# Context tiles split from the loaded tile and turned by DMA, in a gated cross-attention and mixture-of-experts layer

## What was changed

For the windows 1 to 7 (28 tiles) the context is no longer transposed on TensorE. ScalarE writes the high part of a loaded tile, still with tokens on the partitions, into `c_split`, a view of the SBUF region that holds `x_in` (the tile's `x` has been normalised by then); VectorE writes the low part beside it; two DMA transposes on SyncE's queue turn both parts into `cT`. The first tile's transposes stand ahead of the step's `x2` store in the queue, the second's behind it. The uses `("c", t)` leave the list of PSUM banks for these windows, with the waits on them; the `k` projection of `j = 2`, the loads of window `b + 2` and the first load of the experts' weights wait for the DMA transposes instead. The residual tiles, from tile 2 on, are loaded by ScalarE's queue in the middle of the step ahead of the one that uses them, instead of by SyncE's queue at the start of that step.

```diff
--- before.py
+++ after.py
@@ -66,7 +66,7 @@
         tiles = (4 * (b + 1) + 2 * (j % 2), 4 * (b + 1) + 2 * (j % 2) + 1)
         if b == B - 1:
             return [], []
-        return tuple([("x", t), ("c", t)] if j < 2 else [("v", t)] for t in tiles)
+        return tuple([("x", t)] if j < 2 else [("v", t)] for t in tiles)
 
     for g in range(steps):
         b, j = divmod(g, 4)
@@ -96,17 +96,14 @@
 
 
 
-
     steps = 4 * (1 + max(n for kind, n in uses if kind == "v") // TT)
     places, general = {}, []
     for kind, n in uses:
-        g = n + 4 if kind == "oT" else 4 * (n // TT - 1) + n % TT // 2
+        g = n + 4
         if kind == "ranks" and 4 * n + 9 < steps:
             places[kind, n] = "MX", (4 * n + 9) % 2, ("oT", 4 * n + 5)
         elif kind == "oT" and g < steps:
             places[kind, n] = "MX", g % 2, g
-        elif kind == "c" and n >= TT and n % 2 == 0:
-            places[kind, n] = "MX", 1 - g % 2, g
         else:
             places[kind, n] = "G", len(general) % 2, general[-2] if len(general) > 1 else None
             general.append((kind, n))
@@ -165,6 +162,7 @@
         slab = lambda k, n=1: tiles[:, k * KC * S:(k + n) * KC * S]
         x_in = slab(0, 2).bitcast(F32).rearrange("p (t d) -> p t d", t=TT)
         c_in = slab(2, 2).bitcast(F32).rearrange("p (t d) -> p t d", t=TT)
+        c_split = slab(0, 2).rearrange("p (t a d) -> p t a d", t=TT, a=2)
         chunks = lambda z: z.rearrange("p (c s) -> p c s", c=KC)
         xT = [(chunks(slab(4)), chunks(slab(5))), (chunks(slab(8)), chunks(slab(9)))]
         cT = [(chunks(slab(6)), chunks(slab(7))), (chunks(slab(10)), chunks(slab(11)))]
@@ -322,6 +320,8 @@
         mrow_ready = sem("max_rows_ready")
         x_ld = [sem(f"x_loaded{t}") for t in range(TT)]
         c_ld = [sem(f"ctx_loaded{t}") for t in range(TT)]
+        ctx_hi, ctx_lo = sem("ctx_hi_written"), sem("ctx_lo_written")
+        ctx_turned = sem("ctx_parts_turned")
         ln_ready = sem("ln_factors_ready")
         xn_ready = sem("xn_ready")
         chain = sem("vector_chain")
@@ -447,10 +447,7 @@
                                  mrow[TT * h:TT * h + TT, :]).then_inc(m_dma[s], 16)
 
             def load_residual(n):
-                k = n % 2
-                since(sp, x2_st[k], n // 2 * 16)
-                since(sp, xn2_ready, 2 * (n - 1))
-                sp.dma_start(X2[:, k, :], xt[n // TT, n % TT]).then_inc(x2_ld[k], 16)
+                sp.dma_start(X2[:, n, :], xt[0, n]).then_inc(x2_ld[n], 16)
 
             def load_last_residuals():
@@ -475,6 +472,15 @@
                     sp.wait_ge(filled, use["logits", n - 2] + 1)
                 for a in range(2):
                     sp.dma_start_transpose(x2T[:, k, a], row_part(n, a)).then_inc(x2_turned[k], 16)
+
+            def turn_context(n):
+
+                b, t = divmod(n, TT)
+                if b >= 2:
+                    sp.wait_ge(filled, use["k", 4 * b - 7] + 1)
+                sp.wait_ge(ctx_lo, n - TT + 1)
+                for a in range(2):
+                    sp.dma_start_transpose(cT[b % 2][a][:, :, t * P:(t + 1) * P], c_split[:, t, a]).then_inc(ctx_turned, 16)
 
             def load_piece(i):
                 n, e = PIECES[i]
@@ -545,7 +551,8 @@
                     if g == 4:
                         for k in range(2):
                             sp.wait_ge(fw_st[k], len(PIECES) // 3 * 16)
-                    load_residual(g - 4)
+                    if g < 6:
+                        load_residual(g - 4)
                 if g < STEPS - 2:
                     arrange(g)
                 if g < STEPS - 1:
@@ -560,11 +567,15 @@
                     clear_blank_rows(2 * (g - 5))
                 if g >= 5:
                     turn(g - 5)
+                if b < B - 1 and j < 2:
+                    turn_context(4 * (b + 1) + 2 * j)
                 if b:
                     store_x2(g - 4)
+                if b < B - 1 and j < 2:
+                    turn_context(4 * (b + 1) + 2 * j + 1)
                 if g == STEPS - 6:
                     sp.wait_ge(filled, use["k", g - 1] + 1)
-                    sp.wait_ge(filled, use["c", TILES - 1] + 1)
+                    sp.wait_ge(ctx_turned, (B - 1) * TT * 2 * 16)
                     for k in range(3):
                         sp.wait_ge(fw_st[k], len(PIECES) // 3 * 16)
                     load_split("u", 0)
@@ -796,6 +807,13 @@
                 for z in which:
                     hi_part((z, n), (xT if z == "x" else cT)[r][0][:, :, cols], 1.0 if z == "x" else XS)
 
+            def context_hi(n):
+
+                t = n % TT
+                act.wait_ge(xn_ready, n + 1)
+                act.wait_ge(c_ld[t], (n // TT + 1) * 16)
+                nc.scalar.activation(c_split[:, t, 0], c_in[:, t, :], ACT.Copy, scale=XS).then_inc(ctx_hi, 1)
+
             def v_hi(n):
                 act.wait_ge(filled, use["v", n] + 1)
                 nc.scalar.activation(v_view(n // TT % 2, n % TT, False),
@@ -821,8 +839,16 @@
 
             def load_tile(b, t):
 
+                act.wait_ge(ctx_turned, (b - 1) * TT * 2 * 16)
                 nc.scalar.dma_start(x_in[:, t, :], xt[b, t]).then_inc(x_ld[t], 16)
                 nc.scalar.dma_start(c_in[:, t, :], ct[b, t]).then_inc(c_ld[t], 16)
+
+            def load_residual(n):
+
+                k = n % 2
+                act.wait_ge(x2_st[k], n // 2 * 16)
+                act.wait_ge(xn2_ready, 2 * (n - 1))
+                nc.scalar.dma_start(X2[:, k, :], xt[n // TT, n % TT]).then_inc(x2_ld[k], 16)
 
             def gap_exp(w):
                 act.wait_ge(gap_ready, w + 1)
@@ -868,7 +894,7 @@
                 ahead = 4 * (b + 1) + 2 * (j % 2)
 
                 def side(n):
-                    turned_hi(n) if j < 2 else v_hi(n)
+                    turned_hi(n, "x") if j < 2 else v_hi(n)
 
                 loads = j == 2 and b < B - 2
                 exps(hd, 0, 0, 1)
@@ -894,13 +920,19 @@
                     load_tile(b + 2, 3)
                 if 5 <= g < STEPS - 1:
                     normalise2(g - 5)
+                if more and j < 2:
+                    context_hi(ahead)
                 if b == 0:
                     piece_hi(3 * j + 1)
                 exps(hd + 1, 1, 1)
+                if 5 <= g < STEPS - 1:
+                    load_residual(g - 3)
                 if b:
                     hi_part(("oT", g - 4), oT[0][:], 1.0)
                 if more:
                     side(ahead)
+                    if j < 2:
+                        context_hi(ahead + 1)
                 exps(hd + 1, 1, 2)
                 if j == 1 and b >= 2:
                     gap_exp(b - 2)
@@ -999,6 +1031,12 @@
                 for z in which:
                     hi, lo = (xT if z == "x" else cT)[r]
                     lo_part((z, n), lo[:, :, cols], hi[:, :, cols], 1.0 if z == "x" else XS)
+
+            def context_lo(n):
+                t = n % TT
+                dve.wait_ge(ctx_hi, n - TT + 1)
+                nc.vector.scalar_tensor_tensor(out=c_split[:, t, 1], in0=c_in[:, t, :], scalar=XS, in1=c_split[:, t, 0],
+                                               op0=ALU.mult, op1=ALU.subtract).then_inc(ctx_lo, 1)
 
             def v_lo(n):
                 r, t = n // TT % 2, n % TT
@@ -1271,7 +1309,7 @@
                             row_max(mxn + k, k, odd)
 
                 def side(n):
-                    turned_lo(n) if j < 2 else v_lo(n)
+                    turned_lo(n, "x") if j < 2 else v_lo(n)
 
                 maxima(0, 1, 2, 3)
                 probs_lo(hd, 0, 0)
@@ -1297,6 +1335,8 @@
                 probs_lo(hd + 1, 1, 0)
                 if b == 0:
                     piece_lo(3 * j + 1)
+                if more and j < 2:
+                    context_lo(ahead)
                 if b:
                     lo_part(("oT", g - 4), oT[1][:], oT[0][:], 1.0)
                 if j == 1 and b >= 2:
@@ -1307,6 +1347,8 @@
                     outsiders()
                 if more:
                     side(ahead)
+                    if j < 2:
+                        context_lo(ahead + 1)
                 if j == 3 and b < B - 2:
                     for t in range(TT):
                         statistics(TT * (b + 2) + t)
@@ -1401,10 +1443,8 @@
                     return G[:, k, :]
                 if name[0] == "ranks":
                     pe.wait_ge(evacuated, use[since_] + 1)
-                elif name[0] == "oT":
+                else:
                     pe.wait_ge(mx_taken, min(since_ + 2, STEPS) * 2 * TT)
-                else:
-                    pe.wait_ge(mrow_ready, since_ + 2)
                 return MX[:, k, :]
 
             def product(out_, parts, n0=0, n1=None):
@@ -1426,8 +1466,6 @@
             def token_tile(n):
                 pe.wait_ge(xn_ready, n + 1)
                 transposes(("x", n), xn[:, n % 2, :])
-                pe.wait_ge(c_ld[n % TT], (n // TT + 1) * 16)
-                transposes(("c", n), c_in[:, n % TT, :])
 
             def v_parts(n):
```

(8 more changed lines are left out.)

## What the kernel has to compute

```python
def _L0_xattn_ref(x, context, Wq, Wk, Wv, Wo, bo):
    q = (x @ Wq).reshape(B, N, NUM_HEADS, HEAD_DIM).transpose(0, 2, 1, 3)
    k = (context @ Wk).reshape(B, M, NUM_HEADS, HEAD_DIM).transpose(0, 2, 1, 3)
    v = (context @ Wv).reshape(B, M, NUM_HEADS, HEAD_DIM).transpose(0, 2, 1, 3)
    attn = jax.nn.softmax(jnp.einsum('bhnd,bhmd->bhnm', q, k) * scale, axis=-1)
    out = jnp.einsum('bhnm,bhmd->bhnd', attn, v)
    return out.transpose(0, 2, 1, 3).reshape(B, N, INNER) @ Wo + bo

def _L0_ffn_ref(x, gate_w, Wu, Wv, Wo):
    topv, topi = jax.lax.top_k(jnp.einsum('bnd,de->bne', x, gate_w), K)
    w = jax.nn.softmax(topv, axis=-1)
    s = jax.nn.silu(jnp.einsum('bnd,edr->bner', x, Wu)) * jnp.einsum('bnd,edr->bner', x, Wv)
    y_sel = jnp.take_along_axis(jnp.einsum('bner,erd->bned', s, Wo), topi[..., None], axis=2)
    return jnp.einsum('bnkd,bnk->bnd', y_sel, w)

x = x + jnp.tanh(g_xattn[0]) * _L0_xattn_ref(_layernorm(x, axis=-1), ctx_1024, ...)
x = x + jnp.tanh(g_ffn[0]) * _L0_ffn_ref(_layernorm(x, axis=-1), ...)
```

## The kernel as it stood

| | before |
|---|---|
| time, median of 3 runs | 1004.41 us (999.76 to 1004.71) |
| the profiled execution's own time | 1006.75 us |
| its span | 1005.0 us |
| TensorE matmul (PE) busy | 881.4 us, 88% |
| VectorE (DVE) busy | 689.7 us, 69% |
| ScalarE (ACT) busy | 568.6 us, 57% |
| GpSimd (POOL) busy | 528.7 us, 53% |
| chain that ended last | PE 52%, DVE 14%, DMA 11%, ACT 10%, issue 7% |

### One profiled run, no edit

How to read it: one execution, slowest core, us unless ns; L and a number is a source line. 1 busy time by engine, 2 the same in 40 slices (tenths; PEclk the granted TensorE clock), 3 DMA queues, 4 the chain that set the end, 5 groups by cost and what they waited for, 6 DMA issues and landing times.

```text
span 1005.0 us, 22868 instructions
## 1 busy us (share of the span) xinstructions
PE 881.4 (88%) x8250; PEld 537.1 (53%) x8250; DVE 689.7 (69%) x1612; ACT 568.6 (57%) x1022; POOL 528.7 (53%) x643
## 2 busy tenths in 40 slices
PE   4878999999999999999999999997671999899990
PEld 2334555555555555555555555554351787677770
DVE  5577887677787887788788778678476455354440
ACT  4366776557756655765665675565530466455550
POOL 6221344354467447446645654647655255676665
PEclk9999999999999999999999999999895899999996
DMA  7446943845544264354435433763425499999997
GB/s 268 140 151 199 296 122 97 220 106 122 163 128 105 77 190 115 77 157 144 100 86 174 116 80 72 234 204 114 147 79 192 143 189 195 184 215 208 213 171 102
DMA packets 120509, 153.21 MB, mean 152 GB/s; under 512 B 42960, under 2 KB 75728, under 8 KB 119632
## 3 DMA queue, kind: packets, MB, share of 16 engines
q1 hardware_dynamic: 96624, 101.77, 35.5%
q0 software_dynamic: 16864, 37.40, 18.6%
q10 hardware_dynamic: 6912, 12.59, 4.1%
HBM read 67.06 MB, written 56.56 MB: 123 GB/s over the span
## 4 chain that ended last, share of the span: by engine, by line
PE 52%; DVE 14%; DMA 11%; ACT 10%; issue 7%; POOL 3%; SPq 1%; POOLq 0%; ACTq 0%
PE G L1414 26%; DMA out_dram<-V,Ph 8%; PE MX L1678 4%; PE MX L1461 4%; PE ST L1475 3%; PE ST L1476 3%; PE PV L1488 2%; PE PV L1492 2%; DVE Pl L1022 2%; PE PV L1490 2%; ACT Ph L786 2%; PE G L1670 2%; POOL out_dram L750 2%; ACT P L783 2%; POOL expert_rows L657 1%
## 5 line engine op out<-in xcount | busy, mean ns | idle before, releaser
L700 POOL TENSOR_TENSOR Pl<-P,Ph 128x512 f16<-128x512 f32 x128 | 151.6, 1196 | 165.4 <-ACT Ph L786 165.1
L783 ACT ACTIVATE P<-ST 128x512 f32<-128x512 f32 x256 | 154.5, 603 | 115.9 <-PE ST L1476 110.0
L984 DVE TENSOR_REDUCE mx<-MX 128x1 f32<-128x512 f32 x256 | 168.5, 684 | 25.9 <-PE MX L1461 25.9
L786 ACT ACTIVATE Ph<-ST 128x512 f16<-128x512 f32 x256 | 155.7, 608 | 0.3
L750 POOL DMA_INDIRECT out_dram<-V,Ph x78 | 121.8, 1561 | 63.3 <-ACT V L938 44.3
L1678 PE MATMUL MX<-heads,tiles 128*128 128x256 f16 x936 | 117.9, 277 | 4.9 <-DVE heads L1359 4.3
L1488 PE MATMUL PV<-V,Ph 128*128 128x65 f16 x1024 | 112.5, 195 | 9.3 <-issue 9.2
L1488 PEld LDWEIGHTS PV<-V,Ph 128*128 128x128 f16 x1024 | 97.0, 98 | 29.6 <-issue 12.2
L1490 PE MATMUL PV<-V,Ph 128*128 128x64 f16 x1024 | 112.7, 196 | 0.0
L1492 PE MATMUL PV<-V,Pl 128*128 128x65 f16 x1024 | 112.2, 194 | 0.0
L1490 PEld LDWEIGHTS PV<-V,Ph 128*128 128x128 f16 x1024 | 96.4, 98 | 18.0 <-issue 1.0
(11 more groups left out here) (261 smaller groups left out, 1877.7 us busy)
## 6 DMA issues: line engine op xcount, KB each, us to landing
heads<-expert_rows SPq DMA_DIRECT2D x39, 516.0 KB, 5.9
heads<-q_hi SPq DMA_DIRECT2D x124, 64.0 KB, 2.5
heads<-k_hi SPq DMA_DIRECT2D x124, 64.0 KB, 2.7
second_norm<-in_x_dram SPq DMA_DIRECT2D x28, 256.0 KB, 3.4
out_dram<-second_norm SPq DMA_DIRECT2D x28, 256.0 KB, 2.4
tiles<-in_x_dram ACTq DMA_DIRECT2D x24, 256.0 KB, 3.1
tiles<-in_ctx_dram ACTq DMA_DIRECT2D x24, 256.0 KB, 4.1
expert_rows<-zero_rows SPq DMA_DIRECT2D x8, 516.0 KB, 5.5
```

Source lines behind the costliest of these rows:

```text
L700: nc.gpsimd.tensor_tensor(Pl[:, hh, c, :], P32[:, c, :], Ph[:, hh, c, :], ALU.subtract).then_inc(pl_pool, 1)
L783: nc.scalar.activation(P32[:, c, :], ST[:, c % 2, :], ACT.Exp, scale=0.125 / SC2).then_inc(p_ready, 1)
L786: nc.scalar.activation(Ph[:, hh, c, :], ST[:, c % 2, :], ACT.Exp, scale=0.125 / SC2).then_inc(ph_ready, 1)
L984: nc.vector.tensor_reduce(out=mx[:, k // TT, k % TT:k % TT + 1], in_=MX[:, (k + odd) % 2, :], axis=AXX, op=ALU.max).then_inc(mx_taken, 1)
```

## Measured

New time over old: 1.0104, so slower.

| | before | changed |
|---|---|---|
| time, median | 1004.56 us (10 runs, 999.76 to 1008.79) | 1015.05 us (10 runs, 1012.92 to 1021.09) |
| ratio | | 1.0104, 95% interval 1.0079 to 1.0128 |
| span of the profiled execution | 1005.0 us | 1013.3 us |
| start of the last attention step | 708.9 us | 721.5 us |

The change made the kernel 1.0% slower.

A forecast was written before the change was run, and what follows sets the result against it. The prediction took TensorE to bound attention and summed 12.3 + 4 - 3.5 - 1 to about 12 us less, 992 us, range 983 to 1005, with faster by over 0.5% at 0.75.

The forecast's parts named there:

- TensorE bounds attention, so what leaves it comes off the end as long as no new wait takes its place: Attention: TensorE busy 524.4 of 550 us, VectorE 428.6, ScalarE 338.6; work removed from TensorE shortens the kernel absent new waits.
- The gain of 12.3 us for the transposes: TensorE in attention: four float32 transposes removed for each of 28 tiles, 0.44 us per four, 12.3 us saved.
- 4 us for the evacuation wait: Next step's first q product no longer waits for the last x tile's evacuation: 0.3 us in 14 steps, 4 us.
- The splits, counted as no change: ScalarE and VectorE keep the same number of splits, now out of SBUF; no gain was taken there.
- The wait for the transposes, put at 3.5 us in all: k projection of j = 2: 0.5 us of waiting for DMA transposes in each of 7 windows, 3.5 us.
- 1 us for ScalarE: ScalarE stands behind the same transposes before loading the next tiles; loss put at 1 us, not all seen by TensorE.
- The other side, named at 1010 us: DMA transposes land late in SyncE's shared queue or slow VectorE, giving about 1010 us; chance of slower 0.12.
- the 2.01 us subtraction taken as the sign of it: VectorE took 2.01 us for one subtraction with a transpose pair in flight, cited for transposes possibly slowing VectorE.
- The residual loads: Residual tile loads move to another place without being on the path; no time was counted for them.

## Looking back

### Why the prediction was wrong

**The main cause.** The change takes 28 groups of transposes off TensorE, but in attention TensorE was not the only engine that held the end of the work in place. In the two steps of a window that prepare tiles (called j = 0 and j = 1), the split of the context into a high and a low part stays on ScalarE and VectorE. In a j = 1 step VectorE works without a pause for the last 7 us up to the rank counts (`ranks` in the diff), which it must read before TensorE can go on in the j = 2 step. It read them 22.66 us after the start of the j = 1 step before the change and 22.58 us after it. So of the 1.7 us that TensorE saved there, 1.6 us became a wait. The second cost stands behind the first: the DMA transposes in SyncE's queue land shortly before the k projection of j = 2 needs them, and hold up what stands behind them. Each cost hides the other. With VectorE's split cut to 8 of 512 columns the kernel still took 1018.46 us (ratio to before 1.0115); with the transposes replaced by plain copies it took 1006.94 us (0.9976, not told from 1); with both it took 997.41 us (0.9906, interval 0.9872 to 0.9940), against 1.0119 for the changed kernel on the same chip. In the three runs that leave something out the experts get other tokens, and in the last of them much of the difference lies there (4.8 of 14.1 us between the traces lie ahead of the last step). From the first attention step to the last, where the experts' tokens play no part, the traces show the same order: 658.1 us before, 670.4 and 671.1 us changed, 667.0 us with the short split, 665.4 us with plain copies, 654.2 us with both.

These two costs keep the gain away. The loss of 10.5 us comes on top: in the trace 4.8 us in the first window and 6.8 us in the six windows after it. Of these six, the one without a stretch at half clock took 86.66 us against 86.92 us before, and the five with one lost 7.1 us. In a second trace of the changed kernel two windows without such a stretch lost 2.4 and 1.7 us all the same, one behind a wait of 2.0 us for turned tiles and one behind a wait of 2.1 us for the rank counts.

**TensorE bounds attention, so what leaves it comes off the end as long as no new wait takes its place.** This is the step that failed. TensorE was busy for 524.4 of 550 us, but the wait that took the gain was an old one that grew: before the change TensorE already waited 0.5 us for the rank counts in the steps 14, 18, 22 and 26, and in those steps of the changed kernel it waited 2.1 us in all but one. With j = 1 the step became 1.7 us shorter and the j = 2 step 1.6 us longer. With j = 0, 0.88 us of transposes went and the step took 19.82 us instead of 19.75 us: the high split of the context now stands in ScalarE's queue ahead of the exponentials and of the transposed head outputs (oT), and TensorE waits 0.34 us for an exponential and 0.69 us for the low part of oT (0.26 us before). With both splits moved late in the queues a j = 0 step took 19.31 us, so this place is a third price: TensorE waited 9.3 us for exponentials between 150 and 700 us, 0.5 us before the change. No run took it away alone.

**The gain of 12.3 us for the transposes and 4 us for the evacuation wait.** That is 2.3 us a window. Where the two main costs are away, with the short split and plain copies, a window takes 85.2 to 85.4 us instead of 86.7 to 87.0 us, 1.6 us less, with the price on ScalarE still in it. The wait for the last x tile's evacuation, 0.62 us in each j = 1 step, is gone in every version.

**The splits, counted as no change.** Wrong about VectorE's time: the number of splits stayed, but the 28 context splits out of SBUF took 28.2 us, 1.01 us each, where those out of PSUM take 0.68 us. Sixteen of them began while a GpSimd operation on two operands was under way and took 1.23 to 1.30 us, each ending 0.55 or 0.56 us behind that operation. The twelve others took 0.68 us. Cut to 8 columns, the same sixteen took 0.70 to 0.76 us and ended 0.02 to 0.03 us behind GpSimd's operation, the others 0.14 to 0.16 us: the extra time is a wait for GpSimd, whatever the size of the split. VectorE's subtractions of the probabilities, also with both operands in SBUF, show the same in the kernel before: 85 that began with no such operation under way took 0.67 to 0.69 us, twelve of these while a DMA transpose was in flight, and 43 that began inside one took 0.98 us on average and up to 2.01 us. The page "SBUF — State Buffer" of the Trainium skill, in its section "Who interferes with whom", says that a VectorE instruction with two SBUF inputs contends with a GpSimd instruction that reads SBUF, and that the lock on the ports they share is exclusive. The 8-column splits that end with GpSimd's operation agree. On the way to the rank counts the slowness itself cost little: the second split and the subtraction behind it took 2.95 us together, and 2.69 us before the change. What counts there is that the split's work stayed in front of the rank counts; with 8 columns VectorE read them 21.06 us after the start of the j = 1 step.

**The wait for the transposes, put at 3.5 us in all, and 1 us for ScalarE.** Right in place and too small in effect: replacing the transposes by plain copies took the ratio from 1.010 to 0.998. A transpose of 128x512 holds SyncE's queue for 1.26 us and lands 2.5 us after its issue (medians). In the first window, four of them held the queue for 6.65 us; the load of an expert weight piece went out 6.2 us later than before, ScalarE waited 3.05 us for it, and TensorE 1.76 us for the turned tiles. That window lost 4.8 us, which the prediction did not look at: it was worked out from a middle window. With the loads put ahead of the transposes the first four steps took 93.5 us instead of 86.9 us, so that order is worse still. With plain copies and the short split they took 84.7 us, 2.6 us more than before the change; what causes this rest stays open.

**The other side, named at 1010 us.** The prediction gave late landings, or a VectorE slowed beside transposes, as the way to a slower kernel. Landings were late in the first window. VectorE was slowed, but not by transposes: the 2.01 us subtraction taken as the sign of it began inside GpSimd's two subtractions and ended 0.56 us behind them.

```profile
429.87 2.28 POOL L700 TENSOR_TENSOR Pl<-P,Ph 128x512 f16<-128x512 f32 x2
```

So the number near 1010 us came close by another way than the one that was named.

**The clock.** Not foreseen: in the changed kernel the granted clock fell to 0.5 for 3.4 us five times between 150 and 700 us. Before the change it fell there once, at 695.3 us, after TensorE had waited 3.0 us. In the changed kernel TensorE waited 2.1 us for the rank counts at the start of four steps; the clock fell just after three of these waits and stayed up after the fourth. A second trace of the same kernel has such a wait in five steps and a fall after two. A fall cost 1.5 us in a j = 2 step; in a j = 1 step it cost 1.7 us, of which the next step's shorter wait returned 1.0 us. With matmuls put into TensorE's waits for the rank counts, the exponentials and oT, one such stretch was left, and the time was 1017.62 us, ratio 1.0104, as without them; steps that met late transposes took up what the clock gave back. So most of the falls went with the waits, and how much of the 10.5 us the clock accounts for stays open. Open too is the share of each of the two main costs: they overlap, and the runs show only that taking away either alone does not bring the gain.

**The residual loads** were taken as off the path, and that held: with them back on SyncE's queue the ratio was 1.0129 (1.0100 to 1.0159), no better than the changed kernel's.

### What to carry to other kernels

Before work is taken off the busiest engine, read in the steps concerned how far behind the next engine is: here TensorE already waited 0.5 us for VectorE's read of the rank counts, which came 22.66 us after the start of the step before and 22.58 us after the change, so what TensorE gained turned into a longer wait. A short wait behind another engine in the profile before is the sign that this engine is next. Cost an instruction that changes its operands' home from PSUM to SBUF anew, by rows of the same engine with both operands in SBUF beside a busy GpSimd, and not by its old duration (1.23 to 1.30 us here instead of 0.68 us). When removing one suspected cost gives nothing, remove the rival's with it before giving either up: two costs of nearly the same length in parallel hide one another.

### What the runs showed of the hardware

- A VectorE operation on 128x512 with both operands in SBUF took 0.68 us alone. Begun while a GpSimd operation on two operands was under way, the context splits ended 0.55 us behind that operation: 1.23 to 1.30 us in sixteen cases, and 2.62 us where two GpSimd operations followed each other. On 8 columns they took 0.14 to 0.16 us alone and 0.70 to 0.76 us beside such an operation. With one operand in PSUM the splits took 0.67 to 0.69 us in every case.
- GpSimd's operation behind such a split waits in its turn: two subtractions took 2.75 us with a split between them, and 2.28 us in a row.
- The plain DMA copy that replaced each transpose moves the same bytes; it holds SyncE's queue for 0.67 us where the transpose holds it for 1.26 us, and lands as late (2.54 and 2.49 us after its issue; all medians). With it the first window took 85.3 us instead of 86.9 us, and the time went from a ratio of 1.010 to 0.998.
- TensorE's granted clock fell to half for 3.4 us after some waits of 2.1 us and not after others: three of four in one trace of the changed kernel, two of five in another. With 2.2 us of matmuls into an unused bank in the place of the wait, no such fall followed in the steps 10, 22 and 26, and the kernel was not clearly faster than the changed one (ratio to before 1.0075, interval 1.0046 to 1.0104).
